# Second attention of a gated cross-attention kernel: score copies in pairs, keys and values copied out together, key bias added by four tiles

**Trace summary.** The page is one execution under the profiler, slowest core; times in us unless marked ns, Lnnn a source line. Parts: engine busy times, 40 slices in busy tenths (PEclk is TensorE's granted clock), DMA queues, the critical chain, the costliest instruction groups (busy, mean ns, idle before and its releaser), DMA issues. The chain is left out here.

```text
span 1786.6 us, 35172 instructions
## 1 busy us (share of the span) xinstructions
PE 1562.7 (87%) x11991; PEld 1278.4 (72%) x11991; DVE 1289.9 (72%) x3669; ACT 933.6 (52%) x1732; POOL 887.2 (50%) x770
## 2 busy tenths in 40 slices
PE   5899999999999999689767999999999898865895
PEld 5788888888888888678644666666666666653774
DVE  3288888888888887357457888888888887738545
ACT  2455555555555555224125666666766676622442
POOL 2266644455555440010267667776766676003756
PEclk9999999999999999899888999999999999986897
DMA  4542233322222321620110000001000005034585
GB/s 153 185 107 71 71 85 95 87 70 80 70 70 70 88 62 27 242 77 1 43 50 22 20 20 20 20 20 37 20 20 20 20 20 196 2 142 179 156 147 150
DMA packets 92721, 135.37 MB, mean 76 GB/s; under 512 B 13488, under 2 KB 73424, under 8 KB 91952
## 3 DMA queue, kind: packets, MB, share of 16 engines
q1 hardware_dynamic: 82704, 114.02, 21.3%
q0 software_dynamic: 4368, 11.41, 3.3%
q10 hardware_dynamic: 5520, 8.26, 1.2%
HBM read 107.91 MB, written 33.48 MB: 79 GB/s over the span
## 5 line engine op out<-in xcount | busy, mean ns | idle before, releaser
L528 ACT CAST a_pT_hi<-a_t 125x512 fp32r<-125x512 f32 x336 | 175.3, 595 | 277.1 <-PE a_t L477 277.1
L1439 PEld LDWEIGHTS a_t<-ident,a_probs 112*125 112x125 f32 x1536 | 205.0, 188 | 75.9 <-issue 44.9
L1634 DVE TENSOR_SCALAR_CACHE_REDUCE a_probs<-a_s 112x500 f32<-112x500 f32 (+1 forms) x384 | 246.2, 664 | 9.3 <-PE a_s L1416 5.5
L576 DVE CUSTOM_DVE_ANT_0 a_probs<-a_s,cx_mask_add 128x500 f32<-128x500 f32 x336 | 216.9, 674 | 48.8 <-issue 48.7
L1439 PE MATMUL a_t<-ident,a_probs 112*125 112x112 f32 x1536 | 239.5, 282 | 7.7 <-ACT a_pT L1541 5.5
L589 DVE TENSOR_TENSOR a_pT_lo<-a_t,a_pT_hi 125x512 fp32r<-125x512 f32 x336 | 210.9, 683 | 10.7 <-ACT a_pT_hi L528 10.4
L1549 ACT ACTIVATE a_probs<-a_probs,a_row_min 112x1484 f32<-112x1484 f32 x128 | 197.4, 1542 | 33.2 <-DVE a_row_min L1657 33.2
L1541 ACT COPY a_pT<-a_t 125x448 f32<-125x448 f32 x192 | 102.0, 531 | 169.0 <-PE a_t L1439 169.0
L550 ACT ACTIVATE a_probs<-a_probs,a_row_min 128x1500 f32<-128x1500 f32 x112 | 175.6, 1568 | 16.7 <-DVE a_row_min L581 16.7
L42 POOL TENSOR_TENSOR cx_cT_hi<-cx_rawT,cx_ones 128x1500 fp32r<-128x1500 f32 x16 | 43.0, 2687 | 276.5 <-DMA cx_raw<-in_ctx 276.5
L477 PEld LDWEIGHTS a_t<-ident,a_probs 128*125 128x125 f32 x1344 | 163.5, 187 | 11.3 <-ACT a_probs L550 3.0
(11 more groups left out here) (391 smaller groups left out, 3676.8 us busy)
## 6 DMA issues: line engine op xcount, KB each, us to landing
ew_routed<-in_expert_w SPq DMA_DIRECT2D x4, 3072.0 KB, 23.2
cx_rawT<-in_ctxT SPq DMA_DIRECT2D x16, 750.0 KB
cx_raw<-in_ctx SPq DMA_DIRECT2D x16, 750.0 KB
a_rawT<-in_ctxT SPq DMA_DIRECT2D x16, 750.0 KB, 4.2
y_d<-in_expert_w SPq DMA_DIRECT2D x1, 7552.0 KB, 25.7
y_d<-mx_y SPq DMA_DIRECT2D x59, 128.0 KB, 2.5
cx_q_raw<-q_d SPq DMA_DIRECT2D x16, 448.0 KB, 14.3
c_raw<-o_d SPq DMA_DIRECT2D x4, 1792.0 KB, 9.1
```

Of the source, the lines that this page charges most:

```text
L528: act.copy(pT_hi[unit][:, 4 * f:4 * f + 4, r * RT:(r + 1) * RT], t_ps[f][0:KT, :].rearrange("p (k t) -> p k t", t=RT)).then_inc(turn_hi, 1)
L576: ins = dve.tensor_tensor_reduce(probs[s % 2][:, keys], s_ps[c][:, 0:CK], cx.mask_add[p][:, keys], -SCALE, BIG, ALU.add, ALU.min, part_min ...
L1439: mm = pe.transpose(bank[0:KT, r * TT:(r + 1) * TT], probs[u % 2][:, r, j * KT:(j + 1) * KT], ident[0:TT, 0:TT])
L1634: dve.tensor_scalar(probs[p][:, r, c * CK:c * CK + end], s_ps[0:TT, r, 0:end], -SCALE, BIG, ALU.mult, ALU.min, accum_out=part_min[:, p, r, ...
```

**Starting point.**

| what | value |
|---|---|
| median of three executions | 1789.57 us |
| the profiled execution's own time | 1788.38 us |
| its span | 1786.6 us |
| TensorE matmuls, busy | 1562.7 us (87%) |
| VectorE, busy | 1289.9 us (72%) |
| ScalarE, busy | 933.6 us (52%) |
| GpSimd, busy | 887.2 us (50%) |

**Task.**

```python
def _L1_xattn_ref(x, y, Wq, bq, Wk, bk, Wv, bv, Wkv_dca, bkv_dca, qn_w, qn_b, kn_w, kn_b, kn_dca_w, kn_dca_b, Wo, bo):
    ...
    y_dca = y[:, -DCA:, :]
    y_main = y[:, :-DCA, :]
    kv_dca = (y_dca @ Wkv_dca + bkv_dca).reshape(b, DCA, 2, H, HD)
    k_dca = _ln(kv_dca[:, :, 0], kn_dca_w, kn_dca_b)
    v_dca = kv_dca[:, :, 1]
    q = _ln((x @ Wq + bq).reshape(b, s1, H, HD), qn_w, qn_b)
    kv = jnp.concatenate([y_main @ Wk + bk, y_main @ Wv + bv], axis=-1)
    kv = kv.reshape(b, s2, H, 2 * HD)
    k = _ln(kv[..., :HD], kn_w, kn_b)
    v = kv[..., HD:]
    ...
    ctx = _attn(qT, k.transpose(0, 2, 1, 3), v.transpose(0, 2, 1, 3))
    ctx_dca = _attn(qT, k_dca.transpose(0, 2, 1, 3), v_dca.transpose(0, 2, 1, 3))
    ...
    return (ctx + DCA_WEIGHT * ctx_dca) @ Wo + bo

x = x + jnp.tanh(g_xattn[1]) * _L1_xattn_ref(_layernorm(x, axis=-1), ctx_1024, ...)
```

**Patch.** The four score copies of a chunk go two to a slot, in its first two slots, and the row minimum is taken at slot 1 in place of 3. From the second batch on, ScalarE copies values and keys out of the bank in one copy of 512 columns, and this frees the bank; VectorE adds the keys' bias in place, four tiles at a time, in slots 4 (of even steps), 0 and 8 (of odd ones). The sums of the second four tiles' squares go from slot 8 to 6. At the start the extra keys are projected later, and four of the six tiles that are projected ahead come behind the turning of the queries.

```diff
@@ def project(b, j) (TensorE)
-                wait(pe, k_kept, before)
+                wait(pe, k_kept if before <= NKT else v_kept, before)
@@ start of TensorE's list (ScalarE's and VectorE's in the same manner)
-            pe.wait_ge(dca_loaded, 16)
-            for k in range(2):
-                pe.matmul(t_ps[k][:, :], dcaT[:, k * 128:(k + 1) * 128], hw.w[:, 1, :], start=True, stop=True
-                          ).then_inc(dca_made, 1)
...
             turn_tokens(pe, None, xn, xnT, [s_ps[:, 0, :], s_ps[:, 1, :]], ident, xn_ready, xn_turned, xn_kept, xn_kept)
+            pe.wait_ge(dca_loaded, 16)
+            for k in range(2):
+                pe.matmul(t_ps[k][:, :], dcaT[:, k * 128:(k + 1) * 128], hw.w[:, 1, :], start=True, stop=True
+                          ).then_inc(dca_made, 1)
...
-            for pos in range(AHEAD):
+            for pos in range(2):
                 project(1, pos)
             turn_tokens(pe, None, q, qT, [s_ps[:, 0, :], s_ps[:, 1, :]], ident, q_normed, q_turned, q_turn_kept, q_turn_kept)
+            for pos in range(2, AHEAD):
+                project(1, pos)
@@ def keep_values(b, pos) (ScalarE)
-                act.copy(vk[0:own, b % NV, pos, :], kv_bank(b, pos)[0:own, 0:HS]).then_inc(v_kept, 1)
+                if b == 0:
+                    act.copy(vk[0:own, 0, pos, :], kv_bank(b, pos)[0:own, 0:HS]).then_inc(v_kept, 1)
+                    return
+                if b >= NK:
+                    act.wait_ge(k_turned, NCH * (2 * (b - NK) + 1) + pos // 4 + 1)
+                v, k = b % NV, NV + b % NK
+                act.copy(vk[0:own, v:k + 1:k - v, pos, :], kv_bank(b, pos)[0:own, :].rearrange("p (a c) -> p a c", a=2)
+                         ).then_inc(v_kept, 1)
@@ VectorE
-            def keep_keys(b, pos):
+            def keep_keys(pos):
 
                 own = own_keys(pos)
-                dve.wait_ge(v_kept, NKT * b + pos + 1)
-                if b >= NK:
-                    dve.wait_ge(k_turned, NCH * (2 * (b - NK) + 1) + pos // 4 + 1)
-                dve.tensor_tensor(vk[0:own, NV + b % NK, pos, :], kv_bank(b, pos)[0:own, HS:2 * HS], hw.bias[0:own, 0, :], ALU.add
+                dve.wait_ge(v_kept, pos + 1)
+                dve.tensor_tensor(vk[0:own, NV, pos, :], kv_bank(0, pos)[0:own, HS:2 * HS], hw.bias[0:own, 0, :], ALU.add
                                   ).then_inc(k_kept, 1)
+
+            def add_bias(b, c):
+
+                dve.wait_ge(v_kept, NKT * b + 4 * c + 4)
+                whole = 4 if c < NCH - 1 else 3
+                k = vk[:, NV + b % NK, 4 * c:4 * c + whole, :]
+                dve.tensor_tensor(k, k, hw.bias[0:KT, 0:1, :].broadcast_to([KT, whole, HS]), ALU.add).then_inc(k_kept, whole)
+                if whole < 4:
+                    own = own_keys(NKT - 1)
+                    k = vk[0:own, NV + b % NK, NKT - 1, :]
+                    dve.tensor_tensor(k, k, hw.bias[0:own, 0, :], ALU.add).then_inc(k_kept, 1)
...
@@ VectorE, the steps
-                    if j < 4 and there(t - 1):
-                        negated(t - 1, 2, j)
-                    if j >= 4 and there(t):
-                        negated(t, j // 4 - 1, j % 4)
-                    if j == 3 and there(t - 1):
+                    if j < 2 and there(t - 1):
+                        negated(t - 1, 2, 2 * j)
+                        negated(t - 1, 2, 2 * j + 1)
+                    if j in (4, 5, 8, 9) and there(t):
+                        negated(t, j // 4 - 1, 2 * (j % 4))
+                        negated(t, j // 4 - 1, 2 * (j % 4) + 1)
+                    if j == 1 and there(t - 1):
                         row_minimum(t - 1)
-                    if j == 1 and there(t - 1):
                         extra_minimum(t - 1)
...
-                    if t % 2 == 0 and j in (2, 8) and b < B:
-                        sum_squares(b, (2, 8).index(j))
+                    if t % 2 == 0 and j in (2, 6) and b < B:
+                        sum_squares(b, (2, 6).index(j))
...
-                    projected, pos = projected_in(t, j)
-                    if projected < B:
-                        keep_keys(projected, pos)
+                    if t % 2 == 1 and j == 8 and b + 1 < B:
+                        add_bias(b + 1, 0)
+                    if t % 2 == 0 and j == 4 and b < B:
+                        add_bias(b, 1)
+                    if t % 2 == 1 and j == 0 and b < B:
+                        add_bias(b, 2)
```

More of the change, by code:

```diff
@@ L1564, in square_queries @@
                 act.activation(sq[:, t, :], q[:, t, :], ACT.Square).then_inc(q_squared, 1)
+            for pos in range(3):
+                keep_values(0, pos)
+            turn_tokens(None, act, xn, xnT, [s_ps[:, 0, :], s_ps[:, 1, :]], ident, xn_ready, xn_turned, xn_kept, xn_kept)
             for k in range(2):
@@ L1568, in _ @@
                 act.copy(dkv[:, k, 0:HS], t_ps[k][:, 0:HS]).then_inc(dca_kept_v, 1)
-            for pos in range(3):
-                keep_values(0, pos)
-            turn_tokens(None, act, xn, xnT, [s_ps[:, 0, :], s_ps[:, 1, :]], ident, xn_ready, xn_turned, xn_kept, xn_kept)
             for t in range(NTILE):
@@ L1579, in _ @@
                         hw.q_affine)
+            for pos in range(2, AHEAD):
+                keep_values(1, pos)
             for t in ITERATIONS:
@@ L1696, in _ @@
                                   ).then_inc(xn_ready, 1)
-            for k in range(2):
-                dve.wait_ge(dca_kept_v, k + 1)
-                dve.tensor_tensor(dkv[:, k, HS:2 * HS], t_ps[k][:, HS:2 * HS], hw.bias[:, 1, :], ALU.add).then_inc(dca_kept_k, 1)
             dve.wait_ge(bias_made, 1)
@@ L1704, in _ @@
             for pos in range(3):
-                keep_keys(0, pos)
+                keep_keys(pos)
+            for k in range(2):
+                dve.wait_ge(dca_kept_v, k + 1)
+                dve.tensor_tensor(dkv[:, k, HS:2 * HS], t_ps[k][:, HS:2 * HS], hw.bias[:, 1, :], ALU.add).then_inc(dca_kept_k, 1)
             for t in range(NTILE):
                 keep_queries(t)
-                keep_keys(0, 3 + t)
+                keep_keys(3 + t)
                 if t == 4:
@@ L1712, in _ @@
                     query_variances(0)
-            keep_keys(0, NKT - 1)
+            keep_keys(NKT - 1)
             sum_squares(0, 1)
@@ L1719, in _ @@
             begin_norms(0)
-            for pos in range(AHEAD):
-                keep_keys(1, pos)
             rsqrt(ch, qr, qv, qt1, qt2)
@@ L1726, in _ @@
                 dve.tensor_tensor(qh, qh, rh.broadcast_to([TT, 4, H1, HD1]), ALU.mult).then_inc(q_normed, 4)
+            add_bias(1, 0)
             for t in ITERATIONS:
```

**Forecast.** TensorE was taken to bound the second attention (busy 139.0 of 150 us). Keeping 32 us of its 48.2 us score waits, with perhaps 1 us from the reordered start, gave 1757 us, 1738 to 1781 in 8 of 10 cases.

**Effect.** The kernel now needs 0.86% less time.

The changed kernel takes 1774.78 us (median of 4, 1773.3 to 1776.7) against 1790.0 us before (4 runs): ratio 0.9914, 95% interval 0.9896 to 0.9932. It is 15.2 us faster; 32.6 us were forecast (1789.57 less 1757).

The account below looks back on a forecast made before the run.

Parts of the forecast that it names:

- what the pairing removes: Second attention, ahead of score matmuls: banks come free about two slots earlier, so most of TensorE's 48.2 us idle goes.
- two thirds of the 48.2 us kept: Of TensorE's idle time ahead of the score matmuls, 32 us stays as gain after new waits of TensorE.
- 5.1 to 3.8 us: VectorE's key bias work per two steps: twelve adds of 0.42 us, 5.1 us, fall to 3.8 us for a batch.
- the 1024-column add at 1.2 us: VectorE's grouped key bias add: 1.2 us estimated by the slope from 256 to 512 columns (423 to 683 ns).
- ScalarE as the payer: ScalarE's copy grows from 0.37 to near 0.6 us, six times a step; its tight queue gives TensorE new waits.
- The way to the slower side: Longer ScalarE copies between turned tiles, later key normalisation behind grouped add: 0.5 us a step gives 1805 us; slower 0.10.

**Why the forecast of a gain was right and its size wrong.**

**Right: what the pairing removes.** The forecast said that TensorE waits ahead of its score matmuls because VectorE copies the four score banks one in a slot, and that two in a slot would remove most of the 48.2 us. It fell to 5.0 us, and with the pairing alone the kernel took 1753.6 us against 1791.05 us, 37.4 us less.

**Main cause of the small gain.** The rest of the change gave 21.2 us of that back (1753.6 us with the pairs alone, 1774.8 us with the whole change), and as far as the runs tell the grouped bias adds are the part that does it. With the one-slot score copies put back the rest of the change made the kernel slower, 1810.4 us. With the adds cut to one column, and the longer ScalarE copies, the moved sums and the reordered start all in place, it took 1736.0 us. That run leaves out nearly all of the adding; the pairs-alone kernel, which adds tile by tile, lies 17.6 us above it, and the changed kernel 38.8 us.

The changed kernel's cycle of two steps is a loop of engines that wait for each other: GpSimd computes a batch's norms, normalises its keys and squares the next batch's, VectorE waits for those squares to sum them, and in the rest of the cycle VectorE and TensorE wait for each other's tiles. Against the pairs alone the cycle grew from 37.05 to 38.95 us, and TensorE's waits in it from 0.73 to 2.30 us. 1.00 us of the growth lies in the stretch from the norms to the next sum of squares (17.69 us; 16.69 us with the pairs alone). In it GpSimd's three normalisations take 6.71 us for 5.73 us, because one add of 1024 columns meets them. The other 0.90 us lies in the rest of the cycle (21.26 us against 20.36 us). The adds that stand in it, 1.22 us in slot 4 and 0.95 and 0.42 us in slot 0, are about as much work as the six tile adds of 0.42 us that they replace, so it is their lump or place and not their sum. The trace agrees: TensorE waits 0.57 us for the tile copy behind the first and 0.39 us for the one behind the others, and not at all for such copies with the pairs alone. This second part is argued from the trace and was not tried by itself. Nor did any run take the meeting away and leave GpSimd as early as it was; with the normalisations nearly gone the cycle was 37.58 us, so that the meeting and the normalisations' own length together were worth 1.37 us. The moved sums were not tried by themselves either; VectorE waits 0.27 us a cycle for the second squares.

From the third batch on these longer cycles cost 24.8 us. The net loss is smaller because the rest of the change also gains 6.4 us in the first two cycles, where TensorE waits less for a free bank; what is left of the difference lies ahead of and behind the cycles.

**The failed step: two thirds of the 48.2 us kept, the rest given back to ScalarE.** The forecast kept 32 us and held back some 16 us, all for ScalarE, and took VectorE's bias work for a saving, "5.1 to 3.8 us", with no loss from it in the sum. In fact 15.2 us were kept. I sized the 1024-column add at 1.2 us. That length holds in slot 4 (1.22 us), but in slot 8 it took 2.74 us, and VectorE's adds came to 5.33 us a cycle (2.74, 1.22, 0.95 and 0.42), no less than before. I took no account of GpSimd normalising keys in SBUF at that time, nor of the tile copies that stand behind a long add in VectorE's list.

The add of slot 8 starts 0.28 us into a normalisation of 1.94 us and is 1.52 us longer than the one in slot 4; the normalisations are 0.98 us longer. The Trainium skill, page "SBUF — State Buffer", section "SBUF: two separate sides", says that VectorE and GpSimd share one pair of ports under an exclusive lock, which the one that starts first holds for its whole instruction, and that a VectorE instruction with two inputs in SBUF takes it too, against a GpSimd instruction that reads SBUF. By that rule the add waits for a running normalisation and the next normalisation waits for the add. The trace agrees in the main: the stall of 1.52 us is close to the 1.66 us that were left of the normalisation.

**Also wrong: ScalarE as the payer.** I held back a third of the 48.2 us for ScalarE's copy growing from 0.37 to 0.6 us. It did grow (0.59 us), but TensorE's turns waited 5.6 us in all for ScalarE's tile copies, where they waited 5.5 us before. With those copies as long and the adds nearly gone the kernel lost 39 us, so ScalarE had the room.

**The way to the slower side** that the forecast named was longer ScalarE copies and a later normalisation behind the grouped add. Its half on ScalarE did not come. Its half on the add came near what bit, but the normalisation was made longer, not only later, and I priced it only as an unlikely loss over the whole gain, and not as a term of the sum.

**A first reading of the new trace was wrong as well.** The largest new wait of TensorE, 1.1 us behind the 2.74 us add, looked like the cost. When GpSimd was made to wait until the add was done, the add took 1.22 us and that wait went, but the time rose to 1783.7 us. When the add was moved to where VectorE idles the wait went too and the time was 1775.2 us. In both, VectorE waited longer for GpSimd's squares (2.21 and 1.61 us for 0.65 us), and TensorE behind it. The wait at slot 0 was only the place where a slower loop showed.

**What to carry to other kernels.**

When two engines pass work round in a loop, a wait that the trace puts on one place can move to the next when that place is cleared; measure the loop's period between two returning instructions, and ask which stretch of it a change lengthens. Moving work from an operand in PSUM to one in SBUF can save instructions and still cost, as it did here beside GpSimd's normalisations: price it by the neighbours that it will meet, and by what stands behind it in its engine's list. Try each half of a double change by itself: here the pairing alone was better (1753.6 us) than both halves together (1774.8 us).

**What the runs showed of the hardware.**

A VectorE add of 4 columns per partition (four tiles, one each) with both inputs in SBUF took 0.16 us, and 1.56 us when it started 0.39 us into a GpSimd normalisation of 1.94 us. The 1024-column add that started 0.28 us into one took 2.74 us for 1.22 us. The stalls are 1.40 and 1.52 us, and both end 1.8 us into the normalisation: in these two the wait doesn't depend on the add's own size. GpSimd was held up in turn, with a normalisation at up to 2.95 us behind the 1024-column add, but it kept 5.72 us for three behind the 4-column one. VectorE's score copies, which read PSUM and a constant, took 0.67 us beside running normalisations (at 1195.92 and 1196.52 us in the changed kernel) as elsewhere. The merged ScalarE copy of 512 columns took 593 ns against 371 ns for 256, so one such copy is cheaper than two of 256 would be (742 ns).
